# A graph kernel's edge stage: the fourth message summed ahead of the scatter, wider scatter products, and log counts in the last attention

## The edit

In layer 2 the three terms of the fourth message, s1 times y1, are summed over m before the product with w4: ScalarE makes the first term of a tile, GpSimd the second and adds the first, VectorE the third and adds the rest, then multiplies with w4. A tile's messages are then six blocks instead of eight. The lower half of the bank takes one product of 512 columns with the one-hot matrix scaled by y0, the upper half four products of 128 columns, of which the last uses the unscaled one-hot matrix (now kept in four buffers). The extra bank, its sum and its part of the accumulator are gone, and the output takes eight groups of transposes instead of nine and two terms instead of three. In layer 3 the logarithm of the counts is added to the scores ahead of the exponential in place of the product with the counts after it; the scores are kept with the other sign, the sum of a row is taken by the exponential's own instruction, and the normalizing diagonal moves from VectorE to ScalarE, the copy of the turned matrix from ScalarE to VectorE.

```diff
-ACC_W = 640
+ACC_W = 512
...
-            NBLK = 8
+            NBLK = 6
             OHB = 4
             MSGB = 4
             FT = FUNIT // P
-            MLP_BANK, EXTRA_BANK, W_BANK = 7, 2, 3
+            MLP_BANK, W_BANK = 7, 3
+            DOTB = 4
+            AHEAD = 4
...
-            oh = t2("oh", [P, 2, UT, GW])
+            oh = t2("oh", [P, 4, UT, GW])
+            dot1 = t2("dot1", [P, DOTB, MUL])
+            dot2 = t2("dot2", [P, DOTB, MUL])
+            dot3 = t2("dot3", [P, 2, MUL])
...
+                    def second_term(p, b, i):
+
+                        pool.tensor_scalar(dot2[:, i % DOTB, :], sg[:, i, 2 * MUL:3 * MUL], rb[:, b, i, R_Y + 2:R_Y + 3],
+                                           None, ALU.mult).then_inc(s_prod, 1)
+
+                    def add_first(p, b, i):
+
+                        pool.wait_ge(s_dot1, p * PT + i + 1)
+                        pool.wait_ge(s_prod, p * PT + i + 1)
+                        pool.sem_inc(s_gate, 1)
+                        pool.tensor_tensor(dot2[:, i % DOTB, :], dot2[:, i % DOTB, :], dot1[:, i % DOTB, :], ALU.add)\
+                            .then_inc(s_dot2, 1)
+
                     def pair(p, turn, b):
 
                         for i in range(PT):
                             pool.wait_ge(s_msg, p * PT + i + 1)
-                            pool.sem_inc(s_gate_pool, 1)
+                            pool.sem_inc(s_gate, 1)
+                            ahead = (p, b, i + 3) if i + 3 < PT else (p + 1, 1 - b, i + 3 - PT)
+                            pool.wait_ge(s_sg[ahead[2]], ahead[0] * 16 + 16)
+                            pool.sem_inc(s_gate, 1)
+                            second_term(*ahead)
                             gather(turn, 1 - b, i)
+                            add_first(*ahead)
...
+                    for i in range(3, PT):
+                        pool.wait_ge(s_msg, (PAIRS - 1) * PT + i - 2)
+                        pool.wait_ge(s_sg[i], 16 * PAIRS)
+                        second_term(PAIRS - 1, 1, i)
+                        add_first(PAIRS - 1, 1, i)
...
-                        main, extra = ps[i // FT % 2], ps[EXTRA_BANK]
-                        lower = ((main, 0, 0, 0), (main, 1, 0, 2), (main, 2, 0, 3), (main, 3, 0, 4), (extra, 0, 1, 5))
-                        upper_ = ((main, 0, 1, 1), (main, 1, 2, 1), (main, 2, 3, 1), (main, 3, 2, 6), (main, 3, 3, 7))
-                        for n in range(5):
-                            if n == 4 and k == 0:
-                                pe.wait_ge(s_flx, unit + 1)
-                                pe.sem_inc(s_gate_pe, 1)
-                            bank, col, y, blk = lower[n]
-                            pe.matmul(bank[0:GW, col * MUL:(col + 1) * MUL], rows[:, y, :], m[:, blk, :],
-                                      start=(k == 0 and n in (0, 4)), stop=(k == FT - 1 and n >= 3), skip_group_check=True)
-                            bank, col, y, blk = upper_[n]
-                            mm = pe.matmul(bank[GW:P, col * MUL:(col + 1) * MUL], rows[:, y, :], m[:, blk, :],
-                                           start=(k == 0 and n == 0), stop=(k == FT - 1 and n == 4), skip_group_check=True)
+                        main, plain = ps[i // FT % 2], oh[:, 2 * b + i // UT, i % UT, :]
+                        upper_ = ((rows[:, 1, :], 4), (rows[:, 2, :], 4), (rows[:, 3, :], 4), (plain, 5))
+                        pe.matmul(main[0:GW, :], rows[:, 0, :], m[:, 0:4, :].rearrange("p a v -> p (a v)"),
+                                  start=(k == 0), stop=(k == FT - 1), skip_group_check=True)
+                        for n in range(4):
+                            cols = slice(n * MUL, (n + 1) * MUL)
+                            hot, blk = upper_[n]
+                            mm = pe.matmul(main[GW:P, cols], hot, m[:, blk, :],
+                                           start=(k == 0 and n == 0), stop=(k == FT - 1 and n == 3), skip_group_check=True)
...
-                    for n in range(9):
+                    for n in range(8):
                         if n >= 4:
                             pe.wait_ge(s_mT2v if n % 2 else s_mT2a, (n - 4) // 2 + 1)
-                        for j in range(4 if n < 8 else NG):
-                            if n < 8:
-                                c, g = n // 2, (n % 2) * 4 + j
-                                mm = pe.transpose(ps[4 + n % 4][:, j * P:(j + 1) * P],
-                                                  acc[:, g * ACC_W + c * MUL:g * ACC_W + (c + 1) * MUL], ident[:, :])
-                            else:
-                                mm = pe.transpose(ps[4 + n % 4][:, j * GW:(j + 1) * GW],
-                                                  acc[0:GW, j * ACC_W + 4 * MUL:(j + 1) * ACC_W], ident[0:GW, 0:GW])
+                        for j in range(4):
...
+                                terms = ((mT[:, 0, 0, nodes], 0), (mT[:, 3, 1, nodes], 1))
...
+                    def first_term(p, b, i):
+
+                        act.wait_ge(s_sg[i], p * 16 + 16)
+                        if not isinstance(p, int) or p * PT + i >= DOTB:
+                            act.wait_ge(s_dot2, p * PT + i - DOTB + 1)
+                            act.sem_inc(s_gate, 1)
+                        act.activation(dot1[:, i % DOTB, :], sg[:, i, MUL:2 * MUL], ACT.Copy,
+                                       scale=rb[:, b, i, R_Y + 1:R_Y + 2]).then_inc(s_dot1, 1)
...
+                            if i + AHEAD < PT:
+                                first_term(p, b, i + AHEAD)
+                            elif more:
+                                first_term(p + 1, 1 - b, i + AHEAD - PT)
...
+                        dve.wait_ge(s_dot2, p * PT + i + 1)
                         dve.sem_inc(s_gate_dve, 1)
-                        dve.tensor_tensor(out_[:, 0:2, :], w[:, 0:2 * MUL].rearrange("p (a v) -> p a v", a=2),
+                        dve.scalar_tensor_tensor(dot3[:, i % 2, :], feat[:, 3 * MUL:4 * MUL], rb[:, b, i, R_Y + 3:R_Y + 4],
+                                                 dot2[:, i % DOTB, :], ALU.mult, ALU.add).then_inc(s_dot3, 1)
+                        dve.tensor_tensor(out_[:, 0:NBLK - 1:4, :], w[:, 0:2 * MUL].rearrange("p (a v) -> p a v", a=2),
                                           feat[:, None, 0:MUL].to_broadcast([P, 2, MUL]), ALU.mult)
-                        dve.tensor_tensor(out_[:, 2:, :].rearrange("p (a m) v -> p a m v", a=2),
-                                          w[:, 2 * MUL:].rearrange("p (a v) -> p a v", a=2)[:, :, None, :].to_broadcast([P, 2, 3, MUL]),
-                                          feat[:, MUL:].rearrange("p (m v) -> p m v", m=3)[:, None, :, :].to_broadcast([P, 2, 3, MUL]),
-                                          ALU.mult).then_inc(s_msg, 1)
+                        dve.tensor_tensor(out_[:, 1:4, :], w[:, None, 2 * MUL:3 * MUL].to_broadcast([P, 3, MUL]),
+                                          feat[:, MUL:].rearrange("p (m v) -> p m v", m=3), ALU.mult)
+                        dve.wait_ge(s_dot3, p * PT + i + 1)
+                        dve.tensor_tensor(out_[:, 5, :], w[:, 3 * MUL:], dot3[:, i % 2, :], ALU.mult).then_inc(s_msg, 1)
 
                     def flush(unit, side):
 
                         base = dve.value_load(ubase[0:1, bass.ds(unit, 1)], min_val=0, max_val=(NG - 1) * ACC_W)
                         dve.wait_ge(s_sc, unit * FT + FT + 2)
-                        t = acc[0:GW, bass.ds(base + 4 * MUL, MUL)]
-                        dve.tensor_tensor(t, ps[EXTRA_BANK][0:GW, 0:MUL], t, ALU.add).then_inc(s_flx, 1)
                         t = acc[:, bass.ds(base, 4 * MUL)]
                         dve.wait_ge(s_fl, unit + 2)
                         dve.tensor_tensor(t, ps[side][:, :], t, ALU.add).then_inc(s_fl, 1)
...
                     act.wait_ge(q["l"], t * 4 + c + 1)
-                    act.activation(ts3[:, c % 2, :], ps[2][:, :], ACT.Identity, bias=sd3[:, 1, c, bass.ds(t - j * H3, 1)])\
+                    act.activation(ts3[:, c % 2, :], ps[2][:, :], ACT.Identity, bias=sd3[:, 1, c, bass.ds(t - j * H3, 1)],
+                                   scale=-1.0)\
                         .then_inc(q["t"], 1)
 
                 def exp(t, c):
-                    act.wait_ge(q["nm"], t * 4 + c + 1)
-                    act.wait_ge(q["c"], t * 4 + c + 1)
-                    act.activation(e3[:, c % 2, :], lm3[:, c % 2, :], ACT.Exp, bias=nm3[:, c:c + 1]).then_inc(q["e"], 1)
-
-                def turned(t, c):
-                    act.wait_ge(q["p"], t * 4 + c + 5)
-                    act.wait_ge(q["g"], t * 4 + c + 1)
-                    act.activation(pT3[:, c % 2, :, :], psum4(4 + c % 2), ACT.Copy).then_inc(q["pc"], 1)
+                    act.wait_ge(q["m"], t * 4 + c + 1)
+                    act.wait_ge(q["p"], t * 4 + c + 3)
+                    act.activation(e3[:, c % 2, :], lm3[:, c % 2, :], ACT.Exp, bias=mx3[:, c:c + 1], scale=-1.0,
```

(110 more changed lines are left out.)

10 lines of the change are left out of this document (3 added, 7 removed).

## The program it belongs to

```python
# layer 2
x0 = node_feats[:, :MUL]; x1 = node_feats[:, MUL:].reshape(num_nodes, MUL, 3)     # MUL = 128
x0, x1 = _lin_irreps(x0, x1, W_up0, W_up1)
h = edge_feats
for W in (W_mlp1, W_mlp2, W_mlp3):
    h = SILU_2MOM * silu(h @ W / sqrt(W.shape[0]))
w1, w2, w3, w4 = split(h @ W_mlp4 / sqrt(W_mlp4.shape[0]), 4, axis=-1)
s0 = x0[sender]; s1 = x1[sender]
y0 = edge_attrs[:, 0:1]; y1 = edge_attrs[:, 1:4]
p1 = w1 * s0 * y0
p2 = (w2 * s0)[:, :, None] * y1[:, None, :]
p3 = w3[:, :, None] * s1 * y0[:, None, :]
p4 = w4 * einsum('eum,em->eu', s1, y1) / SQRT3
msg0 = segment_sum(concatenate([p1, p4], -1), receiver)
msg1 = segment_sum(concatenate([p2, p3], 1), receiver)
o0, o1 = _lin_irreps(msg0, msg1, W_out0, W_out1)
...
# layer 3, twice; the edges and one loop for each node
h = (x @ W).reshape(N, HEADS, HID)                                                # 4 heads of 256
e = leaky_relu(a_src[src] + a_dst[dst], 0.2)
m = segment_max(e, dst); e = exp(e - m[dst])
alpha = e / (segment_sum(e, dst)[dst] + 1e-16)
out = segment_sum(alpha[:, :, None] * h[src], dst)
```

## Where the time went without the edit

| | before |
|---|---|
| median of 3 runs | 1134.22 us |
| lowest, highest | 1132.74, 1137.79 us |
| the profiled execution, its span | 1134.61 us, 1132.9 us |
| PE, PEld busy | 93%, 67% of the span |
| DVE, ACT, POOL busy | 61%, 40%, 38% |
| edge stage, first to last scatter | 596 to 893 us |
| in it, 680 to 720 us: busy PE, DVE, ACT, POOL | 40.0, 33.9, 26.1, 19.7 of 40 us |
| in it, 600 to 860 us: VectorE (sum of the banks) waits for the scatter | 44.1 us |
| in it, 600 to 860 us: GpSimd (gather) waits for messages, for records | 48.9, 29.7 us |
| products with the attention, first and second convolution | about 947 to 994, 1056 to 1099 us |

### Profiler output for the unedited kernel

One profiled execution on the slowest core, in us unless ns is written; L12 is line 12 of the kernel. 1 busy time (PEld: TensorE's weight loads), 2 busy tenths in 40 slices (PEclk: granted clock), 3 DMA queues, 4 the chain that ended last, 5 costly groups with the idle time before them and its releaser, 6 DMA issues. The chain is left out here.

```text
span 1132.9 us, 23007 instructions
## 1 busy us (share of the span) xinstructions
PE 1058.1 (93%) x7149; PEld 756.3 (67%) x7181; DVE 689.1 (61%) x1739; ACT 455.6 (40%) x1139; POOL 429.4 (38%) x347
## 2 busy tenths in 40 slices
PE   4999979889999999999949999999999989999998
PEld 2444457768787887887736767776777846954883
DVE  8759879845215125124267888888888748714753
ACT  3010049823123023023035666666666416712650
POOL 5777777024172271280026554565455000000000
PEclk9999989989999999999968999999999989999999
DMA  8010000022032032120036666666556120000000
GB/s 283 10 47 9 9 10 8 1 112 75 1 111 74 3 108 74 37 74 0 1 88 182 177 185 177 169 177 165 152 156 157 28 75 1 1 1 0 2 1 37
DMA packets 66716, 84.29 MB, mean 74 GB/s; under 512 B 37937, under 2 KB 41073, under 8 KB 66418
## 3 DMA queue, kind: packets, MB, share of 16 engines
q1 hardware_dynamic: 51058, 44.43, 12.8%
q0 software_dynamic: 15616, 39.34, 12.8%
HBM read 78.29 MB, written 5.44 MB: 74 GB/s over the span
## 5 line engine op out<-in xcount | busy, mean ns | idle before, releaser
L1177 PEld LDWEIGHTS bank<-msg,ohy 128*64 128x64 f32 x1440 | 156.2, 138 | 52.3 <-issue 52.3
L1068 POOL DMA_INDIRECT shared<-xup_dram,rb x144 | 137.1, 952 | 126.4 <-DVE msg L1369 54.3
L1177 PE MATMUL bank<-msg,ohy 128*64 128x128 f32 x1440 | 182.0, 278 | 2.4 <-issue 2.1
L1180 PE MATMUL bank<-msg,ohy 128*64 128x128 f32 x1440 | 182.1, 278 | 0.0
L1271 ACT ACTIVATE ohy<-oh,rb 128x64 f32<-128x64 f32 x576 | 148.4, 335 | 27.0 <-DVE oh L1355 16.9
L1180 PEld LDWEIGHTS bank<-msg,ohy 128*64 128x64 f32 x1440 | 156.2, 138 | 0.0
L294 POOL DMA_INDIRECT records<-rec,pos_i x128 | 136.6, 1068 | 40.7 <-issue 39.7
L1369 DVE TENSOR_TENSOR msg<-bank,shared 128x768 f32<-128x768 f32 x144 | 135.9, 944 | 0.0
L336 PE MATMUL bank<-ohs,ohd 128*128 128x512 bf16 x480 | 110.9, 383 | 4.9 <-DVE ohs L529 3.2
L336 PEld LDWEIGHTS bank<-ohs,ohd 128*128 128x128 bf16 x512 | 50.4, 99 | 65.6 <-DVE ohs L529 4.8
L172 POOL TENSOR_SCALAR wA_hi<-stage 128x2048 fp32r<-128x2048 f32 x7 | 13.4, 1914 | 167.1 <-PE bank L736 167.1
(11 more groups left out here) (277 smaller groups left out, 2249.6 us busy)
## 6 DMA issues: line engine op xcount, KB each, us to landing
w_sb<-in_L_gnn_W_dram SPq DMA_DIRECT2D x12, 512.0 KB
stage<-in_L_gnn_Wq_dram SPq DMA_DIRECT2D x4, 1024.0 KB, 5.1
stage<-in_L_gnn_Wk_dram SPq DMA_DIRECT2D x4, 1024.0 KB
stage<-in_L_gnn_Wv_dram SPq DMA_DIRECT2D x4, 1024.0 KB, 5.1
stage<-in_L_gnn_Wskip_dram SPq DMA_DIRECT2D x4, 1024.0 KB
stage<-in_L_gnn_Wlin_dram SPq DMA_DIRECT2D x4, 1024.0 KB, 5.2
shared<-xup_dram,rb POOLq DMA_INDIRECT x144, 3.7
records<-rec,pos_i POOLq DMA_INDIRECT x128
```

Of the source, the lines that this page charges most:

```text
L1068: pool.indirect_dma_start(sg[:, i, :], None, xup_dram.ap()[:, :], bass.IndirectOffsetOnAxis(ap=rb[:, b, i, R_SRC:R_SRC + 1].bitcast(I32), ...
L1177: pe.matmul(bank[0:GW, col * MUL:(col + 1) * MUL], rows[:, y, :], m[:, blk, :], start=(k == 0 and n in (0, 4)), stop=(k == FT - 1 and n >= ...
L1180: mm = pe.matmul(bank[GW:P, col * MUL:(col + 1) * MUL], rows[:, y, :], m[:, blk, :], start=(k == 0 and n == 0), stop=(k == FT - 1 and n == ...
```

## Timing with the edit

Run time went up by 8.5%.

The kernel after takes 1232.49 us (median of 3 runs, 1229.51 to 1232.69) against 1134.22 us: a ratio of 1.0852, 95% interval 1.0804 to 1.0899, slower by 98 us. The forecast was 1145 us, at most 1166.

What follows compares the result with a forecast made beforehand. GpSimd was to become the edge stage's bound at 17.2 us per pair, 310 us instead of 297: +13, with waits +16, less 5 for last stage and read-out: 1134 + 16 - 5 = 1145 us, range 1105 to 1166.

Steps and rivals of the forecast that it cites:

- the read-out: Last stage: the shorter read-out of the sums was to save 1 to 2 us.
- the last stage: VectorE loses the count product and takes over the copy of the turned matrix; put at 4 us less.
- the slot: Edge stage, GpSimd from gather to gather: about 1.97 us with the added product and sum, so 17.2 us per pair.
- the sum that stands behind the gather that waits for records: Edge stage, GpSimd in order: a tile's sum sits behind the next pair's gather, which waits for its record load.
- everything beyond GpSimd's own busy time: Edge stage: a little more for the waits, taking GpSimd's +13 us to +16.
- The gain on the other side: Edge stage: GpSimd's small operations hide in 0.30 us gaps, TensorE stays the bound, 1098 us; chance of faster 0.31.
- the rest: Last stage and read-out: 5 us less, beside TensorE's 31 us.
- The forecast 0.22 us for each tile: Edge stage, TensorE: products of a half go from 5 x 0.217 to about 4 x 0.217 us, 31 us over 144 tiles.
- a little less work: Edge stage, VectorE: 768 columns become 384 + 128 + 128; no time given.
- the stand-in: Edge stage: nearest record used to size GpSimd's added product of 128 columns, 289 ns.

## Review

### Why the prediction was wrong

The forecast was slower by 11 us, because GpSimd would become the bound at 17.2 us for a pair of eight tiles; the kernel became slower by 98 us. The direction was right, and so was the engine on which the loss arose; the size was not, and what bounded the stage was not GpSimd's total but a loop through it.

**The main cause.** GpSimd's product and sum of 128 columns lengthen its slot between two gathers from 1.25 to 2.26 us. Put into the kernel before with nobody reading their result, these two operations alone gave 1230.26 us (one run), against 1232.49 us for the change; taken from GpSimd and given to VectorE, they left 1153.88 us. The loss has two parts:

- *Amount.* Eight slots and the low part of the MLP's output (1.27 us) are 8 x 2.27 + 1.27 = 19.4 us of GpSimd for a pair, where the kernel before took 16.4 us. With the low part moved from the fifth slot of a pair to the third (one run) GpSimd waited 1.4 us for records in the whole stage, and a pair took 19.6 us: an edge stage (first to last scatter) of 352.3 us instead of 295.2, +57 us.
- *Place.* GpSimd works in order, and the low part of the MLP's output, which TensorE needs for the weights of the next pair, stands behind five gathers that wait for the records. It is now done 11.8 us after the first of them began instead of 7.4. TensorE waits for it, 48.3 us in 360 us of the stage, behind 3.27 us without work the granted clock is 0.50 (1.2 GHz), and the last two scatters of the pair, in whole or in part at this level, hold back the next load of records. One turn of this loop in the kernel after is 11.8 us to the end of the low part, 0.2 to TensorE, 4.6 over weights and scatters to the load, 4.9 to the next first gather: 21.5 us, the whole time of a pair. With the sum left out on every engine the same four steps took 7.2 + 0.3 + 3.1 + 4.8 = 15.4 us. So the longer slots add 4.6 us to a turn, and the third step, whose products are the same but run in part at the lower clock, adds 1.5. Moving the low part to the third slot took the stage from 387.1 to 352.3 us: 35 us for the order.

Of the 94.8 us between the two profiled executions, a further 6.5 us lie ahead of the first scatter, where the first sums now stand behind eight gathers; the read-out and the last stage gave 3.6 us back.

**The step that was mis-sized: the slot.** The time from gather to gather was put at 1.97 us, from operations of 32 partitions, the product with a constant factor: 289 ns for the product, 444 ns for the sum. The sum took 471 ns, the product with one factor for each partition 623 ns, also ahead of the first message, when VectorE was not yet at work on the tiles (three in 1.78 us), and the gather itself 1.02 instead of 0.95 us. The slot was 2.26 us. Over eight slots the missing 0.29 us are 2.3 us for a pair, some 42 us in the stage.

**The step that was missing: the loop.** The prediction named the sum that stands behind the gather that waits for records, but priced everything beyond GpSimd's own busy time at 3 us in all. The order cost 35 us. The profile of before held the chain. GpSimd began its pairs with a wait of some 5 us, six times for records (29.7 us in all, up to 5.9) and otherwise for a message, and the low part came 7.4 us later, 1.7 us ahead of its first use by TensorE, which waited 3.3 us for it in the whole stage. The longer slots make the low part 4.4 us later, which is more than the 1.7 us to spare.

**The gain on the other side was over-sized.** If GpSimd's work cost nothing, the forecast promised 1098 us, 31 us of TensorE and 5 us of the rest. The forecast 0.22 us for each tile are real: from a tile's first product to the next group of products the timeline shows 1.25 us before (734.67 to 735.92) and 1.03 us after (733.50 to 734.53), so the wide product and the narrow ones ran side by side. But with the sum left out altogether, at the old slot of 1.25 us, the kernel took 1115.52 us, 20.7 us less than before, not 36, and the edge stage 12.4 us less, not 31. The loop holds a pair at 15.7 us: TensorE now waits 18.8 us for the low part (600 to 880 us, 0.4 us in the kernel before), which is about what is missing.

**VectorE** was said to get a little less work. Its 768 + 256 columns for a tile become 640 + 256, but in four operations instead of two, 0.46 + 0.41 + 0.54 + 0.28 = 1.69 us of records for a tile instead of 0.41 + 0.94 = 1.36. When VectorE took over GpSimd's two operations (1153.88 us), it was by its profile VectorE that bounded the stage, busy for 36 of 40 us.

**The last stage** was put at 4 us less and gave 2.1 (220.2 to 218.1 us), the read-out at 1 to 2 us and gave 1.5. The product that left VectorE (685 ns for each of 32 chunks) made room for a copy of 687 ns.

### What to carry to other kernels

Before moving work to an engine that looks 38% busy, look at what stands in its queue behind the new work: an operation that another engine waits for moves back by every longer slot ahead of it, and a stage that closes a loop through a load feels that first. Size a small operation by a row of the same form, with as many partitions and the same kind of factor. The 289 ns of the stand-in and the 623 ns of the real product differ in partitions, in the factor and in the output's type. GpSimd's fills with a constant took 195 ns on 32 partitions and on 128, and its sums 444 and 471 ns, so the factor for each partition is the likely cause, though no run isolates it. And test such a move by adding the work to the old kernel with no reader: one run then separates the engine's time from the data's chain.

### What the runs showed of the hardware

GpSimd and VectorE got in each other's way in one combination, at the cost of VectorE. The timeline of the kernel after shows VectorE's scalar_tensor_tensor, whose two tensor operands are both in SBUF, ahead of and beside GpSimd's low part:

```profile
723.27 0.35 DVE L1404 SCALAR_TENSOR_TENSOR dot<-shared,rb,dot 128x128 f32<-128x128 f32 x1 [0.16 <-POOL dot L1093]
...
725.36 1.27 POOL L1080 TENSOR_TENSOR h_lo<-hC,h_hi 128x512 fp32r<-128x512 f32 x1
725.54 1.24 DVE L1404 SCALAR_TENSOR_TENSOR dot<-shared,rb,dot 128x128 f32<-128x128 f32 x1 [0.55 <-issue]
```

The same operation takes 0.35 us and 1.24 us, and ends 0.15 us behind GpSimd's. The long form stands 16 times in the kernel after, each time beside a low part. Over the stage its mean is 456 ns with a median of 352, about 15 us of VectorE; what that costs the kernel no run here isolates. With both operations on VectorE it began later beside the low part (719.27, low part from 718.52 for 1.28 us), took 0.68 us and again ended 0.15 us behind it. The Trainium skill, GPSIMD Engine Reference, section 8 (Key points), says that GpSimd shares its SBUF interfaces with VectorE and contends with its instructions of two SBUF inputs; the trace agrees, with 1.24 us against 0.35.

The same page, section 4.1 (Engine selection), has one-input work on GpSimd at roughly line rate and two-input work about twice as slow as VectorE's. Here 128 columns of the one-input product took 623 ns on GpSimd and of the two-input sum 471 ns, against 275 ns for VectorE's two-input product of as many columns (one operand in PSUM); at this width the measurement decides against sizing by the number of inputs.
